# A two-layer adaLN kernel: the first feed-forward's last gate and up rows in one tile, its chunks chained

### Which function is being tuned?

```python
# INTER = 688, HIDDEN = 256; weights are rows of a 16-entry table
def _L0_ffn_ref(x, lut, gate_idx, up_idx, down_idx):
    def _ghost_linear(x, idx, lut):
        w = lut[idx]
        return jnp.einsum('bsh,oh->bso', x, w)
    gate = _ghost_linear(x, gate_idx, lut)
    up = _ghost_linear(x, up_idx, lut)
    h = jax.nn.silu(gate) * up
    return _ghost_linear(h, down_idx, lut)
...
    x = x + _L0_ffn_ref(_L0_cond_ref(x, cond_2048, ...), ...)
    x = x + _L1_ffn_ref(_L1_cond_ref(x, cond_2048[:, None, :], ...), ...)
```

### What does the change do?

The 48 last gate rows and the 48 last up rows share one tile: the gate rows stand at its partitions 0 to 47, the up rows at 64 to 111, both in PA, and the last tile has no matmuls of its own for up. The hidden rows of that tile and the rows of the down weights lie at partitions 64 to 111. The last down tile of a chunk is issued after the next chunk's first gate and up, and the two residual additions of a chunk stand among VectorE's work on the next chunk's first tile. In chunk 0 the pieces of the first attention and the router's matmuls stand between single gates and ups in another order, and at the end the second attention's `queries_keys(1)` stands ahead of the last down tile; the pieces that ScalarE and VectorE do for the second attention in chunks 2 and 3 stand one or more tiles earlier. What each product computes is unchanged.

```diff
-GCOLS = KT * INTER
+MUP = 64
+GCOLS = KT * MT * P
+UCOLS = KT * (MT - 1) * P
 LG = 8
 LPC = 512 // (2 * LG)
 LCOLS = LPC * LG
-LUSED = 2 * GCOLS + MT * T
+LUSED = GCOLS + UCOLS + MT * T
 LCH = -(-LUSED // LCOLS)
...
         def w0(w, which, kt, m):
 
-            o = which * GCOLS + kt * INTER + m * P
+            o = (GCOLS + kt * (MT - 1) * P if which else kt * MT * P) + m * P
             return w[:, o:o + P]
 
+        def hidden_rows(m):
+
+            return slice(0, P) if m < MT - 1 else slice(MUP, MUP + MLAST)
+
         def w0d(w, m):
-            n = P if m < MT - 1 else MLAST
-            o = 2 * GCOLS + m * T
-            return w[0:n, o:o + T]
+            o = GCOLS + UCOLS + m * T
+            return w[hidden_rows(m), o:o + T]
...
                     exps(LAST, c, 1 - s)
                 if c == 0:
                     values(LAST, 1)
+                if c == 1:
                     looked_up(LAST)
-                if c == 1:
                     context_out(LAST - 1)
-                if c == 2:
-                    looked_up(B)
 
 
             def sum_squares(b):
@@ -604,19 +607,23 @@
                 nc.scalar.activation(sqx[:].unsqueeze(1), rows[:, bass.ds(b, 1), T:2 * T], ACT.Square,
                                      scale=T ** -0.5, accum_out=ssq[:, bass.ds(b, 1)]).then_inc(S["ssq"], 1)
 
+            def gated(c, m):
+                k = MT * c + m
+                act.wait_ge(S["g"], k + 1)
+                unless_first(act, S["hf"], k - 1)
+                nc.scalar.activation(sil[hidden_rows(m), m % 2, :],
+                                     PA[0:P if m < MT - 1 else MLAST, (m % 2) * 512:(m % 2 + 1) * 512], ACT.Silu).then_inc(S["sil"], 1)
+
+            def rounded(c, m):
+                k = MT * c + m
+                act.wait_ge(S["hf"], k + 1)
+                unless_first(act, S["dn"], k + 1 - MT)
+                nc.scalar.copy(h_hi[hidden_rows(m), m, :], hf[hidden_rows(m), m % 2, :]).then_inc(S["hh"], 1)
+
             def gate_chunk(c, between):
                 for m in range(MT):
-                    n = P if m < MT - 1 else MLAST
-                    g = PA[0:n, (m % 2) * 512:(m % 2 + 1) * 512]
-                    act.wait_ge(S["g"], MT * c + m + 1)
-                    if m >= 2:
-                        act.wait_ge(S["hf"], MT * c + m - 1)
-                    else:
-                        unless_first(act, S["hf"], MT * c)
-                    nc.scalar.activation(sil[0:n, m % 2, :], g, ACT.Silu).then_inc(S["sil"], 1)
-                    act.wait_ge(S["hf"], MT * c + m + 1)
-                    unless_first(act, S["dn"], MT * c)
-                    nc.scalar.copy(h_hi[0:n, m, :], hf[0:n, m % 2, :]).then_inc(S["hh"], 1)
+                    gated(c, m)
+                    rounded(c, m)
                     between(m)
 
             def scaled(b):
@@ -676,28 +683,40 @@
                 for t in range(TPC):
                     sum_squares(TPC * c + t)
 
-            def earlier(c):
-                return lambda m: totals(c - 1) if m == MT // 2 - 1 else None
-
-            def meanwhile3(m):
-                if m == 0:
+            def meanwhile2(m):
+                if m == 2:
+                    totals(1)
+                if m == MT - 1:
                     act.wait_ge(S["gcol"], 6)
                     act.wait_ge(S["rstd"], 2 + 3 * NEWTON)
                     scaled(0)
+
+            def meanwhile3(m):
+                if m == 0:
+                    modulated(0, PD)
                 if m == 1:
-                    modulated(0, PD)
-                if m == 2:
                     squares(0, PD)
                     scaled(1)
+                if m == 2:
+                    values1(0, 0, PD)
                 if m == 3:
-                    values1(0, 0, PD)
+                    modulated(1, PD)
+                if m == 4:
+                    high_parts(0)
+                if m == 5:
                     totals(2)
-                if m == 4:
-                    modulated(1, PD)
-
-            gate_chunk(0, lambda m: context_out(LAST) if m == 1 else None)
-            gate_chunk(1, earlier(1))
-            gate_chunk(2, earlier(2))
+
+            gated(0, 0)
+            looked_up(B)
+            gated(0, 1)
+            rounded(0, 0)
+            context_out(LAST)
+            rounded(0, 1)
+            for m in range(2, MT):
+                gated(0, m)
+                rounded(0, m)
+            gate_chunk(1, lambda m: totals(0) if m == 2 else None)
+            gate_chunk(2, meanwhile2)
             gate_chunk(3, meanwhile3)
             act.wait_ge(S["gb"], 1)
 
...
                 ins.then_inc(S["w2r"], 1)
 
 
-            def chunk(c, between):
-                pe.wait_ge(S["ch"], TPC * c + TPC)
-                pe.wait_ge(S["cl"], TPC * c + TPC)
-                if c == 0:
-                    pe.wait_ge(S["w0"], -(-2 * GCOLS // LCOLS))
+            def half(c, m, which, bank, done):
+                if m == 0 and which == 0:
+                    pe.wait_ge(S["ch"], TPC * c + TPC)
+                    pe.wait_ge(S["cl"], TPC * c + TPC)
+                if c == 0 and m == 0:
+                    pe.wait_ge(S["w0"], -(-(GCOLS + UCOLS) // LCOLS))
                     pe.wait_ge(S["k3"], 4 * B)
                     pe.wait_ge(S["max"], 8 * B)
+                unless_first(pe, S["hf"], MT * c + m - 1)
                 tok = slice(c * CH, (c + 1) * CH)
-
-                def up(m):
-                    for which, bank, done in ((0, PA, "g"), (1, PB, "u")):
-
-                        unless_first(pe, S["hf"], MT * c + max(m - 1, 0))
-                        o = bank[:, (m % 2) * 512:(m % 2 + 1) * 512]
-                        k = 0
-                        for kt in range(KT):
-                            for w, v in ((w0_hi, c_hi), (w0_hi, c_lo), (w0_lo, c_hi)):
-                                ins = mm(o, w0(w, which, kt, m), v[:, kt, tok], start=(k == 0), stop=(k == 3 * KT - 1))
-                                k += 1
-                        ins.then_inc(S[done], 1)
-
-                def down(m):
-                    n = P if m < MT - 1 else MLAST
-                    pe.wait_ge(S["hl"], MT * c + m + 1)
-                    if m == 0 and c == 0:
-                        pe.wait_ge(S["gcol"], 4)
-                        pe.wait_ge(S["w2"], 1)
-                    elif m == 0:
-                        pe.wait_ge(S["x1"], TPC * c)
-                    for t in range(TPC):
-                        o = PC[:, t * T:(t + 1) * T]
-                        for k, (v, w) in enumerate(((h_hi, w0_hi), (h_hi, w0_lo), (h_lo, w0_hi))):
-                            ins = mm(o, v[0:n, m, t * P:(t + 1) * P], w0d(w, m), start=(m == 0 and k == 0 and t % 2 == 0),
-                                     stop=(m == MT - 1 and k == 2 and t % 2 == 1))
-                    ins.then_inc(S["dn"], 1)
-
-                lag = 2 if c == 0 else 1
-                for m in range(MT):
-                    up(m)
-                    if c == 0:
-                        between(m)
-                    if m >= lag:
-                        down(m - lag)
-                    if c > 0:
-                        between(m)
-                for m in range(MT - lag, MT):
-                    down(m)
+                k = 0
+                for kt in range(KT):
+                    for w, v in ((w0_hi, c_hi), (w0_hi, c_lo), (w0_lo, c_hi)):
+                        ins = mm(bank[:, (m % 2) * 512:(m % 2 + 1) * 512], w0(w, which, kt, m), v[:, kt, tok],
+                                 start=(k == 0), stop=(k == 3 * KT - 1))
+                        k += 1
+                ins.then_inc(S[done], 1)
+
+            def gate(c, m):
+                half(c, m, 0, PA, "g")
+
+            def up(c, m):
+                half(c, m, 1, PB, "u")
+
+            def gate_up(c, m):
+
+                gate(c, m)
+                if m < MT - 1:
+                    up(c, m)
+
+            def down(c, m):
+                r = hidden_rows(m)
+                pe.wait_ge(S["hl"], MT * c + m + 1)
+                if m == 0 and c == 0:
+                    pe.wait_ge(S["gcol"], 4)
+                    pe.wait_ge(S["w2"], 1)
+                    pe.wait_ge(S["w0"], LCH)
+                for t in range(TPC):
+                    if m == 0 and t % 2 == 0:
+                        unless_first(pe, S["x1"], TPC * (c - 1) + t + 2)
+                    o = PC[:, t * T:(t + 1) * T]
+                    for k, (v, w) in enumerate(((h_hi, w0_hi), (h_hi, w0_lo), (h_lo, w0_hi))):
+                        ins = mm(o, v[r, m, t * P:(t + 1) * P], w0d(w, m), start=(m == 0 and k == 0 and t % 2 == 0),
+                                 stop=(m == MT - 1 and k == 2 and t % 2 == 1))
+                ins.then_inc(S["dn"], 1)
+
+            def chunk(c, between):
+                gate_up(c, 0)
+                down(c - 1, MT - 1)
+                between(0)
+                for m in range(1, MT):
+                    gate_up(c, m)
```

(135 more changed lines are left out.)

### What does the profiler show before the change?

The page is one execution under the profiler, slowest core; times in us unless marked ns, Lnnn a source line. Parts: engine busy times, 40 slices in busy tenths (PEclk is TensorE's granted clock), DMA queues, the critical chain, the costliest instruction groups (busy, mean ns, idle before and its releaser), DMA issues. The chain is left out here.

```text
span 695.5 us, 15435 instructions
## 1 busy us (share of the span) xinstructions
PE 576.1 (83%) x5113; PEld 346.3 (50%) x5147; DVE 414.1 (60%) x947; ACT 325.3 (47%) x592; POOL 119.0 (17%) x161
## 2 busy tenths in 40 slices
PE   3799999999879999796487877875299999999992
PEld 1344555555546655353354444543156666666661
DVE  1676898899853434342789999996423333333331
ACT  2455777777743234244467777763022222222220
POOL 4211212214311000000000000000203333322221
PEclk9987999999999999998589999997599999999997
DMA  8854555545820000007545565660101111111110
GB/s 293 208 120 121 133 118 123 131 118 127 162 62 2 1 1 0 1 1 179 162 105 143 139 148 139 151 145 23 39 9 46 45 45 41 31 38 38 46 31 3
DMA packets 29415, 60.30 MB, mean 87 GB/s; under 512 B 5989, under 2 KB 16647, under 8 KB 26952
## 3 DMA queue, kind: packets, MB, share of 16 engines
q1 hardware_dynamic: 20624, 25.68, 12.5%
q0 software_dynamic: 6432, 18.46, 12.5%
q10 hardware_dynamic: 2328, 15.75, 9.4%
HBM read 58.75 MB, written 7.81 MB: 96 GB/s over the span
## 5 line engine op out<-in xcount | busy, mean ns | idle before, releaser
L1266 DVE TENSOR_REDUCE nmax<-PB 128x2 f32<-128x512 f32 x128 | 85.7, 682 | 22.9 <-PE PB L822 21.1
L532 ACT ACTIVATE probs<-PC 128x512 f32<-128x512 f32 x128 | 74.1, 609 | 22.3 <-PE PC L834 21.3
L751 ACT CAST probs<-PC 128x1024 bf16<-128x1024 f32 x19 | 19.2, 1012 | 113.7 <-PE PC L1177 95.3
L1678 DVE TENSOR_TENSOR probs<-PC,probs 128x1024 bf16<-128x1024 f32 x19 | 23.3, 1225 | 80.8 <-ACT probs L751 71.4
L1169 PE MATMUL PA<-arena,probs 128*128 x227 | 54.2, 390 | 7.5 <-issue 3.7
L822 PE MATMUL PB<-small 64*128 64x256 bf16 x256 | 52.1, 294 | 6.3 <-DVE nmax L1266 6.0
L1188 PE MATMUL PD<-arena,probs 128*128 x456 | 53.1, 273 | 2.5 <-issue 2.5
L1169 PE MATMUL PB<-arena,probs 128*128 x210 | 48.6, 379 | 0.9
L447 POOL DMA_DIRECT2D arena<-in_w_all x16 | 8.5, 532 | 234.6 <-DVE arena L1515 138.3
L1188 PEld LDWEIGHTS PD<-arena,probs 128*128 128x128 bf16 x456 | 44.4, 98 | 8.3 <-issue 3.4
L834 PE MATMUL PC<-small 64*128 64x256 bf16 x256 | 46.7, 284 | 0.7 <-DVE small L1282 0.5
(11 more groups left out here) (208 smaller groups left out, 1130.4 us busy)
## 6 DMA issues: line engine op xcount, KB each, us to landing
arena<-idx_low ACTq DMA_DIRECT2D x15, 1024.0 KB
wst<-in_w_all SPq DMA_DIRECT2D x48, 256.0 KB, 2.7
arena<-in_w_all POOLq DMA_DIRECT2D x16, 384.0 KB, 5.5
arena<-in_idx_all SPq DMA_DIRECT2D x1, 2176.0 KB, 9.8
arena<-in_cond SPq DMA_DIRECT2D x16, 128.0 KB, 7.4
small<-in_x SPq DMA_DIRECT2D x16, 128.0 KB, 10.2
arena<-idx_low POOLq DMA_DIRECT2D x2, 1024.0 KB, 14.5
tok_r<-rows SPq DMA_DIRECT2D x1, 2048.0 KB, 14.3
```

Source lines behind the costliest of these rows:

```text
L532: nc.scalar.activation(probs[:, c, o], PC[:, o], ACT.Exp, scale=SCALE0).then_inc(S["ex"], 1)
L1266: v.tensor_reduce(nmax[:, c, s, :], PB[:, s * 512:(s + 1) * 512].rearrange("p (a k) -> p a k", k=T), AX.X, ALU.max, negate=True).then_inc( ...
```

### How fast was the old version?

| | |
|---|---|
| median of 3 runs | 701.62 us (699.9 to 705.38) |
| profiled execution: time, span | 697.13 us, 695.5 us |
| granted TensorE clock, mean | 0.94 |
| PE, DVE, ACT busy over the span | 576.1, 414.1, 325.3 us |
| PE busy in 200 to 210 us, clock | 5.54 of 10 us, 0.93 |
| PE busy in 232 to 257 us, clock | 23.95 of 25 us, 1.00 |
| PE busy in 257 to 282 us, clock | 23.95 of 25 us, 1.00 |
| PE busy in 282 to 316 us, clock | 28.39 of 34 us, 0.95 |
| PE busy in 316 to 340 us, clock | 12.02 of 24 us, 0.68 |

### What happened to the run time?

Change in run time: -2.8%.

The changed kernel took 682.42 us (median of 4 runs, 680.27 to 684.5), the kernel before 702.15 us beside it (4 runs, 699.9 to 705.38). The ratio is 0.9715 with a 95% interval of 0.9664 to 0.9766, so the kernel is 16.4 to 23.6 us faster. The two profiled executions differ by 15.7 us: the spans are 695.5 and 679.8 us.

A forecast was written before the change was run, and what follows sets the result against it. The prediction took TensorE to bound the first feed-forward; 5.2 + 1.8 + 3.5 + 3.5 = 14.0 us gained at the last residual, reaching the end whole, gave 688 us, with a range of 681 to 696 us.

The forecast's parts named there:

- That TensorE bounds the feed-forward: First feed-forward, 218 to 311 us: TensorE's matmuls follow without gaps except at chunk ends and in chunk 3; ScalarE, VectorE have slack.
- The last tile's up matmuls: Last tile of each of four chunks: six matmuls removed, about 1.3 us each time, 5.2 us in all.
- the chained chunks: At two chunk ends: the wait for the last hidden tile, 0.9 us each, gets filled; 1.8 us.
- The earlier pieces in chunk 3: Chunk 3: ScalarE and VectorE work a tile earlier removes waits of 1.99 and 0.89 us and slow matmuls; 3.5 us counted.
- The reordered chunk 0: Start of the feed-forward: waits of 1.43 and 3.04 us, then slow running; `norm_and_router` stands in the second wait; 3.5 us.
- the slow matmuls behind the wait: Chunk 0, behind the 3.04 us wait: TensorE then ran slowly; counted within the 3.5 us, without a size of its own.
- That the gain reaches the end whole: From the last residual to the kernel's end: weight loads and second attention begin earlier by the same amount, 14.0 us.
- That the earliest pieces buy nothing more: End of the feed-forward: earlier `queries_keys(1)` and low parts add no gain, as VectorE waits 9.26 us for the first weights.
- The forecast's way to a slower kernel: Chunk 0 queue stalls and second attention's longer lower clock: about 704 us; within 1% 0.06, slower by over 1% 0.02.

### Why was the prediction right?

The main cause of the gain is that TensorE's own stream in the first feed-forward became shorter and lost its waits: from the first gate to the last residual the traces show 107.6 us against 123.6 us, 16.0 us less. The end of that stretch starts the load of the experts' weights, and from there to the end of the kernel 1.5 us were lost again (379.8 against 378.3 us). The medians differ by 19.7 us, the two traces by 15.7 us. The remaining 4 us can't be told from the spread of the runs: the kernel before was timed at medians of 702.15, 697.51 and 698.6 us on three occasions. So the forecast, a gain of 14 us to 688 us, is nearer to what the traces show than to the measured 682.42 us, which lies 1.4 us inside the lower end of the stated range.

**That TensorE bounds the feed-forward** is right. With six unread matmuls put back where the last up tile had been, each of the first three chunks grew by 1.3 us, what six matmuls take. The Trainium skill ("TensorE: Matmul & The Clock Gate", "Wait — 56ns, not 53.3ns?") puts back-to-back matmuls of 512 columns at 215.7 ns from start to start at the full clock; the trace agrees, with 1.30 us from a gate group of six to its up group.

**The last tile's up matmuls** were put at 5.2 us, 1.3 us in each of four chunks, and **the chained chunks**, in which the last down tile waits behind the next chunk's first gate and up, at 1.8 us, two waits of 0.9 us. For a middle chunk that makes 2.2 us. Chunk 2 fell by 2.26 us and chunk 1 by about as much (2.3 to 2.5 us), so both sizes hold. Put back one at a time the two parts cost 4.2 and 3.3 us, but these costs can't be added, as they overlap. In chunk 2 the chain alone would have brought 0.96 us and the shared tile alone 0.72 us, since without the up matmuls the wait at the chunk's end grows from 0.89 to 1.47 us; together they brought 2.26 us.

**The earlier pieces in chunk 3** were put at 3.5 us of some 4.5 us, beside the 1.3 us of the up matmuls there: 4.8 us in all. The chunk fell by 5.9 us, counted without the down tile that it takes over from chunk 2. This is the term that was mis-sized most, and its parts differ from the forecast's. The waits of 1.99 and 0.89 us went whole, and so did 1.7 us of slow matmuls behind the first. The forecast left out a wait of 0.55 us for the second batch's row, which went too, and one of 1.63 us for the last hidden tile, which shrank to 0.44 us. Against this, the second batch's queries and keys moved into the stretch with 1.9 us, which the forecast left out as well. With the pieces of ScalarE and VectorE one tile later again the chunk took 3.4 us more. Of the wait of 1.99 us the chained down tile alone then filled 1.4 us and the gate behind it ran at the full clock, so part of what the forecast gave to the earlier pieces comes from the chain; late pieces would instead hold up the last hidden tile (a wait of 1.68 us against 0.44 us).

**The reordered chunk 0** was put at 3.5 us and brought 4.2 us up to the first down tile. With the old order back, the waits of 1.43 and 3.03 us came back; with the router's matmuls alone back, a wait of 1.75 us came and the first down tile stood 2.6 us later. One step here missed: I had named the slow matmuls behind the wait among what goes, and the lower clock came in the changed kernel too (five recorded gate matmuls took 2.17 us against 2.34 us before). The gain is the waits alone.

**That the gain reaches the end whole** is right in the main: of 16.0 us in the traces 14.5 us arrive. The first weight piece follows the last residual by 14.7 us before and 15.2 us after, and by the experts' first matmuls 1.2 of the lost 1.5 us are there already. How much of this is the change and how much spread, one trace of each can't tell.

**That the earliest pieces buy nothing more** is right: VectorE waits 13.3 us instead of 9.3 us for the first weight piece. With the second batch's queries and keys and the first batch's high and low parts put back at the very end of the feed-forward, the last chunk was 1.1 us shorter and the wait 9.3 us again. Their early place costs a microsecond of the gain.

By stage, the forecast's terms against the traces are 3.5 and 4.2 us up to the first down tile, 1.3 and 1.2 us for the rest of chunk 0, 2.2 and 2.5 us for chunk 1, 2.2 and 2.3 us for chunk 2, and 4.8 and 5.9 us for chunk 3: 14.0 us forecast, 16.0 us shown.

The forecast's way to a slower kernel was that the queues of ScalarE and VectorE stall each other in the reordered chunk 0 and that the second attention then runs longer at the lower clock. The first did not come: up to the first down tile of the changed kernel no wait over 0.16 us stands. Of the second there is a trace: in the 38 us behind the last residual the granted clock was 0.66 and 0.63 in the two halves, and 0.70 and 0.67 in the kernel before.

### What carries over to other kernels?

Where one engine's stream sets the pace, price what is taken out of it at full, and look for the waits at the seams: the cheapest filler is work that is ready and that the stream holds anyway, such as the router's matmuls behind an attention's last normalisation. When two parts of a change act on the same wait, what each is worth depends on whether the other is in: at one chunk end they were worth 0.96 and 0.72 us alone and 2.26 us together, and cost 1.54 and 1.30 us when taken out. So such costs are not to be added up, and the kernel before and the changed one belong in the same table. Before moving work ahead of the point that starts a long load, ask whether its own consumer waits for that load: here it did, and the move cost 1.1 us.

### What did the runs show of the hardware?

TensorE's clock fell while the engine was busy. Stretches of 2 us of the changed kernel (columns: stretch, its length, busy us and count of PE, PEld, DVE, ACT, POOL, granted clock, DMA share, GB/s):

```profile
202.00:204.00 2.00, 2.00 (x51) 1.37 (x50) 0.78 (x2) 1.79 (x2) 0.00 (x0) 1.00 0.01 4
204.00:206.00 2.00, 2.00 (x21) 2.00 (x20) 1.64 (x4) 1.35 (x3) 0.00 (x0) 1.00 0.00 0
206.00:208.00 2.00, 1.93 (x11) 1.17 (x12) 1.61 (x8) 0.36 (x1) 0.00 (x0) 0.73 0.02 4
208.00:210.00 2.00, 2.00 (x9) 1.30 (x7) 0.75 (x2) 0.18 (x1) 0.00 (x0) 0.50 0.04 8
```

From 202 to 206 us the profile counts TensorE as busy throughout, from 203 us on with look-up matmuls of 16 columns and router matmuls of 16 and 4 columns, and behind them the clock went to its lower level, 1.2 GHz. The five recorded matmuls of the third gate then took 2.17 us, where five take 1.24 us at the full clock. In the kernel with `queries_keys(1)` and the low and high parts put back at the feed-forward's end, the third gate took 2.72 us for six and the low level lasted to about 215 us. In the kernel before, the clock fell at the same place behind idle time: TensorE was busy for 1.58 of the 6 us from 204 to 210 us, and the clock of the last 2 us was 0.65. The Trainium skill ("TensorE: Matmul & The Clock Gate", "What's actually happening") says that the gate is set by how busy TensorE has been and lists the lower level under idle; the row of 204 to 206 us shows it behind a stretch without idle time, of narrow matmuls. Whether their width is the reason was not tried.

The length of that low stretch differs between executions. With `queries_keys(1)` and the low and high parts put back at the end, the code up to the first down tile is that of the changed kernel, and yet this part took 19.28 us against 17.62 us, without a wait. The stage from the first down tile to chunk 0's last took 15.7 us in the changed kernel and in two others, but 17.3 us with chunk 0's old order and 18.6 us with the router's matmuls back, at the lower clock and without a new wait of that size; whether the order or the execution makes that difference is open. Differences of one or two microseconds in chunk 0 are therefore read from the waits, not from the stage.
